# A node tile's gram products lag its norming by half a round in the sort loop of a graph network kernel

### Which function is being tuned?

```python
xn = _layernorm(x, axis=-1)
x = x + _L0_gnn_ref(xn, edge_index, edge_weight, ...) + _L0_mix_ref(xn[None], ...)[0]
...
messages = x[col] * edge_weight[:, None]          # _L0_gnn_ref
agg = jax.ops.segment_sum(messages, row, num_segments=N)
...
p_attn = jnp.einsum('bhnd,bhne->bhde', k, v) / seq_len   # _L0_mix_ref: k, v are linear in xn
out = jnp.einsum('bhnd,bhde->bhne', q, p_attn)
```

### Which lines change?

ScalarE norms the last node tile, T - 1, ahead of the loop. Within the loop it norms tile r at the end of round r as before, but now as the tile of order r + 1: TensorE's code is the same, and its gram in round r takes the tile that was normed before, which is tile T - 1 in round 0 and tile r - 1 after that. ScalarE's wait for `xs` to come free is now for the gram of the same round. Behind the loop, one tile fewer is normed.

```diff
-                def keep_tile(t):
+                def keep_tile(t, order):
                     one = bass.ds(t, 1)
-                    s.wait_ge(gram_step, 1 + t)
+                    s.wait_ge(gram_step, 1 + order)
...
+                keep_tile(T - 1, 0)
                 with s.Fori(0, ER) as r:
...
-                    keep_tile(r)
-                for t in range(ER, T):
-                    keep_tile(t)
+                    keep_tile(r, r + 1)
+                for t in range(ER, T - 1):
+                    keep_tile(t, t + 1)
```

### What does the profiler show before the change?

The page is one execution under the profiler, slowest core; times in us unless marked ns, Lnnn a source line. Parts: engine busy times, 40 slices in busy tenths (PEclk is TensorE's granted clock), DMA queues, the critical chain, the costliest instruction groups (busy, mean ns, idle before and its releaser), DMA issues. The chain is left out here.

```text
span 2603.4 us, 41458 instructions
## 1 busy us (share of the span) xinstructions
PE 1889.2 (73%) x9976; PEld 1473.6 (57%) x9976; DVE 1532.2 (59%) x3628; ACT 1039.9 (40%) x2274; POOL 1547.6 (59%) x1234
## 2 busy tenths in 40 slices
PE   1788877877777896499458867666666508999980
PEld 0556643434434686499447744444444508999980
DVE  8888855555555323266566566666666505666653
ACT  4676610000000133365433355555555305565650
POOL 0445447777777300778611277777776077778766
PEclk9999988687777796699779988988888558999995
DMA  8000033333333300566300033333335046666654
GB/s 343 1 1 1 1 121 105 105 105 105 105 105 105 49 0 22 204 243 229 127 19 21 31 108 108 108 108 108 108 108 98 0 149 221 241 235 233 252 182 148
DMA packets 114677, 303.57 MB, mean 117 GB/s; under 512 B 25364, under 2 KB 64408, under 8 KB 101464
## 3 DMA queue, kind: packets, MB, share of 16 engines
q0 software_dynamic: 50816, 130.72, 18.1%
q1 hardware_dynamic: 44096, 152.25, 16.0%
q10 hardware_dynamic: 19736, 20.29, 2.2%
HBM read 256.59 MB, written 46.57 MB: 116 GB/s over the span
## 5 line engine op out<-in xcount | busy, mean ns | idle before, releaser
L893 PE MATMUL p_part<-edge_rows,one_hot 128*128 128x256 f32 x1664 | 617.6, 488 | 296.0 <-DVE one_hot L743 131.4
L893 PEld LDWEIGHTS p_part<-edge_rows,one_hot 128*128 128x128 f32 x1664 | 324.9, 227 | 551.3 <-DVE one_hot L743 220.8
L664 POOL DMA_INDIRECT edge_rows<-xn_d,gather_idx x416 | 393.9, 947 | 152.4 <-issue 123.1
L664 POOL DMA_INDIRECT edge_rows<-xj_d,gather_idx x416 | 393.9, 947 | 134.0 <-issue 115.7
L1318 POOL TENSOR_TENSOR w_lo_e<-w_raw_early,w_hi_e 128x2048 fp32r<-128x2048 f32 x72 | 332.5, 4635 | 68.8 <-ACT w_hi_e L1281 68.8
L792 DVE TENSOR_TENSOR node_sums<-node_sums,p_part 128x256 f32 x416 | 174.6, 420 | 201.6 <-PE p_part L893 199.0
L1301 ACT ACTIVATE p_H_e<-p_H_e,bias_e 128x256 f32<-128x256 f32 x384 | 155.9, 444 | 228.7 <-PE p_H_e L1375 228.7
L684 ACT ACTIVATE att<-a_rows,edge_rows 128x128 f32 x416 | 161.3, 399 | 211.0 <-DMA edge_rows<-xj_d,gather_idx 209.6
L672 ACT ACTIVATE gather_idx<-sorted_edges 128x4 int32 (+1 forms) x214 | 42.6, 201 | 505.7 <-PE p_part L893 480.9
L364 POOL DMA_INDIRECT edges_d<-scatter_rec,scatter_idx x115 | 129.4, 1125 | 191.9 <-ACT scatter_rec L409 161.8
L743 DVE SCALAR_TENSOR_TENSOR one_hot<-iota_row,sorted_edges,att 128x128 f32<-128x128 f32 x416 | 144.4, 347 | 147.7 <-ACT att L684 137.7
(11 more groups left out here) (335 smaller groups left out, 3974.9 us busy)
## 6 DMA issues: line engine op xcount, KB each, us to landing
w_raw_early<-in_f_w SPq DMA_DIRECT2D x78, 1024.0 KB, 5.3
w_raw_e<-in_f_w SPq DMA_DIRECT2D x24, 1024.0 KB, 5.2
rows_e<-rows_d SPq DMA_DIRECT2D x50, 256.0 KB, 2.8
rows_d<-zero_rows SPq DMA_DIRECT2D x24, 512.0 KB, 18.2
y_d<-out_rows_e ACTq DMA_DIRECT2D x48, 256.0 KB, 3.1
edge_rows<-xn_d,gather_idx POOLq DMA_INDIRECT x416, 2.7
edge_rows<-xj_d,gather_idx POOLq DMA_INDIRECT x416, 2.8
bias_e<-in_f_b SPq DMA_DIRECT2D x50, 132.0 KB, 2.2
```

Of the source, the lines that this page charges most:

```text
L664: g.indirect_dma_start(out=rows[:, s, :], out_offset=None, in_=table, in_offset=bass.IndirectOffsetOnAxis(ap=idx[:, s // QT, s % QT:s % QT ...
L893: nc.tensor.matmul(part[s % 4][0:P, 0:D], hot[:, s, :], rows[:, s, 0:D], start=True, stop=True).then_inc(summed, 1)
```

### How fast was the old version?

| what | before |
|---|---|
| time, median of 3 runs | 2605.22 us (2603.17 to 2605.72) |
| profiled execution: time, span | 2605.17 us, 2603.4 us |
| TensorE matmuls, busy | 1889.2 us (73%) |
| VectorE, ScalarE, GpSimd, busy | 1532.2, 1039.9, 1547.6 us |
| matmuls of the placing (L581) | 828, 190.3 us |
| one norming of a tile on ScalarE (L398, L400, L401) | 492 ns each |

### What did the forecast say?

No engine is full; a circle through VectorE, TensorE and ScalarE's normed tile sets the 11.24 us round. Saving 26.4 us of waits less about 1 gives 25.4 us: 2580 us, between 2572 and 2588.

### Faster or slower?

New time over old: 0.9849, so faster.

The changed kernel takes 2565.97 us (median of 4 runs, 2563.12 to 2567.7) against 2605.47 us before: a ratio of 0.9849, 95% interval 0.9833 to 0.9864, or 39.5 us less. The forecast had the direction right and the size wrong: 25 us were expected.

The account below looks back on a forecast made before the run.

Parts of the forecast that it names:

- the wait lies on the path, once a round: Sort loop: TensorE's 1.17 us wait for ScalarE's normed tile ahead of the gram lengthens each 11.24 us round.
- the wait is worth 1.17 us a round, 26.4 us in all: Sort loop, TensorE: waits of 28.3 us, less 1.9 behind the loop, leave 26.4 us saved, 1.15 a round.
- a wait behind the loop: TensorE's longest wait for the normed tile, 1.9 us, was put behind the loop, where nothing changes.
- the rest of VectorE's idle time stays: Sort loop: VectorE idles 1.90 us a round; all but the 1.17 us is the gram itself and stays.
- ScalarE just absorbs its later start: Sort loop: ScalarE norms about 2.1 us later, just absorbed by 2.13 us idle ahead of its next one-hot tile.
- About 1 us for the norming ahead of the loop: Ahead of the loop: norming, three times 0.49 us, delays round one by up to 1.5 us, partly hidden; about 1 charged.
- nothing changes behind the loop, and what follows moves forward whole: Behind the sort loop: the wait there is unchanged, and all that follows moves forward by the whole saving.
- The way to the other side, a lower clock: Sort loop: denser TensorE drops from 1.00 to 0.69, adding 1.6 us a round, about 2614 us; slower by over 0.2%: 0.03.

### Why was the prediction right in direction and wrong in size?

The main cause of the gain is TensorE's wait for the normed tile ahead of the gram. It was worth 1.44 us in each of 23 rounds, about 33 us in all, of the 39.5 us that the change saved. It lay on a circle that sets the length of a round: VectorE makes one-hot tiles, TensorE places column 6, does the gram, places column 7, and that frees a buffer for VectorE. VectorE sits idle once in a round, at this place, and works for the rest of it, so a round is its work and this one wait:

| kernel | round, us | VectorE's wait | VectorE's work |
|---|---|---|---|
| before the change | 11.24 | 1.90 | 9.34 |
| changed | 9.56 | 0.46 | 9.10 |
| changed, with a wait for another tile of ScalarE put ahead of the gram | 10.88 | 1.77 | 9.11 |
| before, with ScalarE norming earlier in the same round, no lag | 9.72 | 0.46 | 9.26 |
| before, GpSimd's scatters left out | 10.87 | 2.00 | 8.87 |
| lag and two work tiles, scatters left out | 9.32 | 0.46 | 8.86 |

(Medians from 95 to 285 us; the work is the round less the wait.) With the norming moved to an earlier place in the same round, and nothing else changed, the kernel before took 2570.46 us: the wait for the normed tile is gone, and VectorE's wait falls by the same 1.44 us as with the change. The other 0.24 us a round, 5.5 us in all, is VectorE's work, which the scatters lengthen: by 0.47 us a round before the change and by 0.24 after it, against the kernels without them.

- **That the wait lies on the path, once a round: right.** With a wait for another tile of ScalarE put back at the same place in the changed kernel, the round grew again from 9.56 to 10.88 us and the kernel to 2595.04 us.
- **That the wait is worth 1.17 us a round, 26.4 us in all: the step that failed.** The number was read from the row of the gram's matmul, which counts idle time from the end of the matmul before, as the profile gives it. But the wait stands ahead of the gram's weight load, and TensorE loads weights while earlier matmuls run (in the changed kernel the gram's load starts at 214.32, while column 6's matmuls end, by the profile, at 214.67 us). Three times the wait was worth 0.26 to 0.27 us more than the matmul's row says, and only 0.08 or 0.09 less than the weight load's: 1.44 us before the change (matmul 1.17, weight load 1.52), 1.31 where a wait was put back (1.05 and 1.39), 1.54 without scatters (1.28 and 1.63). The term should have been 23 x 1.44 = 33.1 us.
- The forecast also took 1.9 us off the waits' total of 28.3, as a wait behind the loop. That longest wait was the first round's (1.87 us, at 81.08); the one behind the loop took 0.60 us and stayed. By its own price the term was 27.7 us.
- On this the Trainium skill says, on the page "Perfetto Trace Analysis", section "Tensor Engine Instruction (MATMUL, LD_WEIGHTS)", that the end of a matmul in the profile is a model from its size, and that TensorE can pull weight loads ahead of matmuls in flight. This case agrees: before the change column 6's weight loads ended at 281.88 and its matmuls, by the profile, at 282.23 us; without the wait the gram's weight loads follow without a gap.
- **That the rest of VectorE's idle time stays: right, once the wait has its price.** Of 1.90 us a round 0.46 are left, which is 1.90 less 1.44.
- **That ScalarE just absorbs its later start: right, but a term was left out.** ScalarE waits 0.63 us a round for the gram and was never late with a one-hot tile once the loop was under way. Norming later also starts GpSimd's scatters later in a round, and VectorE's second one-hot tile of a round, 0.62 us beside a scatter before, takes 0.43 us now. VectorE's work is 9.10 or 9.11 us in the two kernels that norm behind the gram and 9.26 and 9.34 in the two that norm ahead of it. The forecast had no such term; it is the 0.24 us a round. That it hangs on the moment of the norming is read from these four kernels; no run changed that moment alone.
- **About 1 us for the norming ahead of the loop: about right.** Before the change the first gram's weight load waited 2.21 us. After it that load waited for nothing, but started only 0.8 us earlier (80.31 against 81.08 us), so some 1.4 us were paid in the first round, as far as one trace of each can tell.
- **That nothing changes behind the loop, and what follows moves forward whole: right within half a microsecond.** The last grams follow each other at 4.43 and 2.33 us against 4.36 and 2.33. The last gram starts 37.3 us earlier, and the first gather of the next stage 36.8 us earlier (317.14 against 353.98).
- **The way to the other side, a lower clock: did not happen.** It was granted at 1.00 through the loop, with TensorE's matmul row at 48.8 of 50 us instead of 43.2. (By its own terms, 23 times 1.57 less 25.4, that way would have led to about 2616 us and not 2614.)

The sum of what was shown is 23 x (1.44 + 0.24) = 38.6 us, of which 36.8 arrive at the first gather. The profiled execution gained 5.5 us more between the last gather of layer 0 (873.4 before, 836.6 after) and the first matmul of `p_q` in layer 1 (1489.0 and 1446.7), in code that was not touched. The same stretch took 615.6 us before, 610.1 after, 610.4 with the wait put back and 614.0 with the earlier norming, so it does not go with the change; what moves it was not tried.

### What carries over to other kernels?

Read a wait of TensorE from the weight loads (PEld), not only from the matmuls: a semaphore that holds a weight load costs nearly its time from the end of the last weight load. Here that wait was 1.52 us and worth 1.44, where the matmul's row showed 1.17. Find the engine that closes the circle and split its round into its work and its waits, before and after: the price of a wait and a change in the work then come apart. Where a loop goes in a circle through several engines, as here, a wait on the circle lengthens every round even when no engine is full. Giving an engine more freedom can cost time: with two buffers in place of one wait, GpSimd's scatters came at another moment, were held up, and three quarters of the gain were lost (2594.78 us against 2565.97).

### What did the runs show of the hardware that was not expected?

A scatter issued by GpSimd and VectorE's instructions hold each other up. The one-hot tiles of VectorE (from 90 to 290 us: busy time, mean ns) took 433 ns on average in the kernel before without scatters, 491 ns before the change and 466 ns after it:

```profile
L505 DVE TENSOR_SCALAR hot_tile<-tile_ix,edge_high 128x416 fp32r<-128x416 f32 x129 | 55.9, 433 | 36.1 <-PE p_sorted L577 36.1
L509 DVE TENSOR_SCALAR hot_tile<-tile_ix,edge_high 128x416 fp32r<-128x416 f32 x124 | 60.9, 491 | 34.1 <-PE p_sorted L581 34.1
L510 DVE TENSOR_SCALAR hot_tile<-tile_ix,edge_high 128x416 fp32r<-128x416 f32 x146 | 68.1, 466 | 9.6 <-PE p_sorted L582 9.6
```

In the other direction, with the lag and two work tiles, single scatters took up to 6.19 us instead of about 1.1. One ran from 197.39 to 202.17 us, one from 216.34 to 222.53; VectorE's next gaps began at 201.33 and 221.70. In this kernel all 15 scatters of more than 1.5 us ended 0.83 to 0.85 us after the beginning of the first gap that VectorE came to, and so did the two of the kernel that norms earlier (5.84 and 1.98 us) and the three of the changed kernel (2.50 and 2.51 us). Without scatters the rounds of the kernel with two work tiles, 9.31 to 14.37 us, all took 9.31 to 9.34.

On this the Trainium skill says, on the page "SBUF — State Buffer", section "Who interferes with whom", that VectorE, in instructions that use its second pair of ports, and GpSimd lock each other out of that pair, and that a transfer issued by GpSimd waits for its descriptors meanwhile. The long scatters agree with it: each ended only after VectorE had paused. But most scatters beside a busy VectorE took 0.96 to 1.23 us, so what makes one wait for a gap and another not, beyond the moment at which it comes, stays open.
